# Work after each graph layer done by groups of four tiles inside the layer's own block

## The edit

The gather and the attention of a sparse layer, its rest, its elementwise work, its layer norm, the projection and the store stand in one block. The 32 tiles are taken as eight groups of four. The chunks go from narrow (eight tiles, one slot each) to wide (one tile, ten slots), and when the last tile of a group is done, one step of a three-stage pipeline runs: stage one for this group (normalise the heads; ELU in layer 1), stage two for the group before (residual sum, mean), stage three for the one before that (scale, turn, project, store). The wide chunks hold tiles 0, 1 and 2 to 4, so group 0 becomes ready after the last chunk, and group 1 two chunks ahead of it. The running maximum, sum and denominator now start from the node's own row for all tiles, and the rest comes ahead of the chunks. Biases of the projections are added by a second matmul of one row. In layer 3 the scatters of finished groups are put between the gathers, two chunks behind. ScalarE's order in the all-node attention changes as well: `take(t + 1, 1)` and `take_turned(t - 1, 0)` come one or two `sign` steps earlier.

```diff
+CHUNK_ORDER = (7, 6, 5, 4, 3, 2, 1, 0)
+GROUPS = T // 4
...
+def group_order():
+    done_at = {t: -1 for t in range(ALONE, T)}
+    for p, c in enumerate(CHUNK_ORDER):
+        for t in range(CHUNKS[c][0], CHUNKS[c][0] + CHUNKS[c][1]):
+            done_at[t] = p
+    ready = [max(done_at[t] for t in range(4 * g, 4 * g + 4)) for g in range(GROUPS)]
+    order = sorted(range(GROUPS), key=lambda g: ready[g])
+    return order, [[i for i, g in enumerate(order) if ready[g] == p] for p in range(-1, len(CHUNK_ORDER))]
...
+        chunks = [(c, *CHUNKS[c]) for c in CHUNK_ORDER]
+        _, steps_after = group_order()
+        most = max(n for _, n, _ in CHUNKS)
...
+            last_load(sp)
+            rest_sync(sp)
+            last_store(sp)
...
+            rest_gpsimd(pool)
+            for p, (c, _, n, w) in enumerate(chunks):
+                if p >= BUFFERS:
+                    pool.wait_ge(chunk_used, p - BUFFERS + 1)
                 for s in range(n * w):
                     at = first[c] + s
-                    pool.indirect_dma_start(got[c % BUFFERS][:, s, :], None, table,
+                    pool.indirect_dma_start(got[p % BUFFERS][:, s, :], None, table,
                                             bass.IndirectOffsetOnAxis(ap=ranks[:, at:at + 1].bitcast(U32), axis=0)
-                                            ).then_inc(gathered[c % BUFFERS], 16)
+                                            ).then_inc(gathered[p], 16)
...
+            for i in steps_after[0]:
+                last_scalar(act, i)
+            raise_weights(0)
+            for p in range(len(chunks)):
+                if p + 1 < len(chunks):
+                    raise_weights(p + 1)
+                for i in steps_after[p + 1]:
+                    last_scalar(act, i)
+            for i in (GROUPS, GROUPS + 1):
+                last_scalar(act, i)
...
+            own_state(V)
+            V.memset(denom[:, :, :], 1.0)
+            V.drain()
+            rest_vector(dve)
+            V.drain()
...
+                V.tensor_reduce(part_denom[:, 0:n, :], wt.rearrange("p (n w) h -> p n h w", n=n), AX.X, ALU.add)
+                V.tensor_tensor(dent, dent, keep, ALU.mult)
                 V.tensor_tensor(prod[:, 0:n * w, :].rearrange("p s (h f) -> p s h f", h=H),
-                                got[c % BUFFERS][:, 0:n * w, value_at:value_at + D].rearrange(
+                                got[p % BUFFERS][:, 0:n * w, value_at:value_at + D].rearrange(
                                     "p s (h f) -> p s h f", h=H),
                                 wt.unsqueeze(3).to_broadcast([P, n * w, H, HD]), ALU.mult)
-                V.tensor_tensor(own_prod[:, 0:n, :].rearrange("p t (h f) -> p t h f", h=H),
-                                own_rows[:, t0:t0 + n, :].rearrange("p t (h f) -> p t h f", h=H),
-                                own_wt.unsqueeze(3).to_broadcast([P, n, H, HD]), ALU.mult)
+                V.tensor_tensor(acct.rearrange("p t (h f) -> p t h f", h=H), acct.rearrange("p t (h f) -> p t h f", h=H),
+                                keep.unsqueeze(3).to_broadcast([P, n, H, HD]), ALU.mult)
                 V.drain()
                 V.engine_nop().then_inc(chunk_used, 1)
...
+            for i in steps_after[0]:
+                last_vector(dve, i)
             powers(0)
-            for c in range(len(CHUNKS)):
-                if c + 1 < len(CHUNKS):
-                    powers(c + 1)
-                products(c)
+            for p in range(len(chunks)):
+                if p + 1 < len(chunks):
+                    powers(p + 1)
+                products(p)
+                for i in steps_after[p + 1]:
+                    last_vector(dve, i)
+            for i in (GROUPS, GROUPS + 1):
+                last_vector(dve, i)
...
+def layer1_end(nc, ident, z, acc, denom, wqkv, bqkv, q, kv, kv_dram):
...
+                    nc.tensor.matmul(qkv_ps[j][:, b, 0:3 * D], z_t[i % 2][:, a * P:(a + 1) * P], w[:, :],
+                                     start=True, stop=False)
+                    last = nc.tensor.matmul(qkv_ps[j][:, b, 0:3 * D], ones[:, :], bias[:, :], start=False, stop=True)
+                last.then_inc(multiplied, 1)
...
+                V.tensor_scalar(neg[step % 2][:, :, :], four(acc, step), 0.0, None, ALU.min).then_inc(neg_ready, 1)
+                V.tensor_scalar(four(acc, step), four(acc, step), 0.0, -1.0, ALU.max, ALU.add)
+                V.drain()
+                V.tensor_tensor(four(z, step), four(z, step), four(acc, step), ALU.add)
+                V.drain()
...
+def layer2_end(nc, ident, z, acc, denom, wout, bout, w3, rdeg, root, support, support_dram):
+        def store(sp):
+            for i in range(GROUPS):
+                g = order[i]
+                sp.wait_ge(sup_ready, i + 1)
+                sp.dma_start(node_view(support_dram)[:, 4 * g:4 * g + 4, :], support[:, 4 * g:4 * g + 4, :]
+                             ).then_inc(sup_stored, 16)
+            sp.wait_ge(sup_stored, 16 * GROUPS)
+        def tensor(pe, step):
+            if step == 0:
+                pe.wait_ge(w_loaded, 48)
+                pe.wait_ge(eps_ready, 1)
+            if step < GROUPS:
+                pe.wait_ge(acc_ready, step + 1)
+                if step >= 2:
+                    pe.wait_ge(acc_t_ready, step - 1)
+                for a in range(4):
+                    last = nc.tensor.transpose(acc_ps[step % 2][:, a * P:(a + 1) * P], acc[:, 4 * order[step] + a, :],
+                                               ident[:, :])
+                last.then_inc(acc_turned, 1)
+                pe.wait_ge(acc_t_ready, step + 1)
+                if step >= 2:
+                    pe.wait_ge(mean_ready, step - 1)
+                for a in range(4):
+                    nc.tensor.matmul(out_ps[step % 2][:, a, :], acc_t[step % 2][:, a * P:(a + 1) * P], w_out[:, :],
+                                     start=True, stop=False)
+                    last = nc.tensor.matmul(out_ps[step % 2][:, a, :], ones[:, :], bias[:, :], start=False, stop=True)
+                last.then_inc(out_done, 1)
+            if step >= 2:
+                i = step - 2
+                pe.wait_ge(z_ready, i + 1)
+                if i >= 1:
+                    pe.wait_ge(z_t_ready, i)
+                for a in range(4):
+                    last = nc.tensor.transpose(z_ps[:, a * P:(a + 1) * P], z[:, 4 * order[i] + a, :], ident[:, :])
+                last.then_inc(z_turned, 1)
+                pe.wait_ge(z_t_ready, i + 1)
+                if i >= 1:
+                    pe.wait_ge(sup_ready, i)
+                for a in range(4):
+                    last = nc.tensor.matmul(sup_ps[:, a, :], z_t[i % 2][:, a * P:(a + 1) * P], w_3[:, :],
+                                            start=True, stop=True)
+                last.then_inc(sup_done, 1)
+        def scalar(act, step):
+            if step == 0:
+                act.wait_ge(eps_ready, 1)
+                nc.scalar.activation(root[:, :], rdeg, ACT.Sqrt).then_inc(rooted, 1)
+            if step < GROUPS:
+                act.wait_ge(acc_turned, step + 1)
+                if step >= 2:
+                    act.wait_ge(out_done, step - 1)
+                nc.scalar.copy(acc_t[step % 2][:, :], acc_ps[step % 2][:, :]).then_inc(acc_t_ready, 1)
+            if 0 <= step - 1 < GROUPS:
+                i = step - 1
+                act.wait_ge(mean_ready, i + 1)
+                for a in range(4):
+                    t = 4 * order[i] + a
+                    last = nc.scalar.activation(square[:, a, :], z[:, t, :], ACT.Square, bias=mean[:, t:t + 1],
+                                                accum_out=var[:, t:t + 1])
+                last.then_inc(squared, 1)
+                act.wait_ge(squared, i + 1)
+                nc.scalar.activation(four(dev, i), four(var, i), ACT.Sqrt, scale=1.0 / D, bias=eps[:, :]
+                                     ).then_inc(dev_ready, 1)
+            if step >= 2:
+                i = step - 2
+                act.wait_ge(z_turned, i + 1)
+                if i >= 2:
+                    act.wait_ge(sup_done, i - 1)
+                nc.scalar.copy(z_t[i % 2][:, :], z_ps[:, :]).then_inc(z_t_ready, 1)
+                act.wait_ge(sup_done, i + 1)
+                if i == 0:
+                    act.wait_ge(rooted, 1)
+                for a in range(4):
+                    t = 4 * order[i] + a
+                    last = nc.scalar.activation(support[:, t, :], sup_ps[:, a, :], ACT.Identity, scale=root[:, t:t + 1])
+                last.then_inc(sup_ready, 1)
...
+            if step < GROUPS:
+                heads = four(acc, step).rearrange("p t (h f) -> p (t h) f", h=H)
+                inverse = four(denom, step)
+                V.reciprocal(inverse, inverse)
+                V.drain()
+                V.tensor_tensor(heads, heads, inverse.rearrange("p t h -> p (t h)").unsqueeze(2).to_broadcast(
+                    [P, 4 * H, HD]), ALU.mult).then_inc(acc_ready, 1)
```

(150 more changed lines are left out.)

534 lines of the change are left out of this document (268 added, 266 removed).

## The computation

```python
# 4096 nodes, 128 features, a sparse adjacency (about 3 entries in a row with the diagonal)
x = _layernorm(x + _L0_gnn_ref(x, adj, ...))      # top-p attention over all nodes, two steps
x = _layernorm(x + _L1_gnn_ref(x, adj, W, a))
x = _layernorm(x + _L2_gnn_ref(x, adj, adj, Wqkv, bqkv, Wout, bout, graph_bias))
x = _layernorm(x + _L3_gnn_ref(x, adj, W))

def _L1_gnn_ref(h, adj, W, a):                    # 4 heads of 32
    hp = (h @ W).reshape(n, H, FH)
    e = leaky_relu(s[:, :, None] + d[:, None, :], 0.2)
    attn = softmax(where(adj > 0, e, -inf), axis=2)
    return elu(einsum('hij,jhf->ihf', attn, hp).reshape(n, H * FH))

def _L2_gnn_ref(x, adj, mask, Wqkv, bqkv, Wout, bout, graph_bias):
    q, k, v = split(x @ Wqkv + bqkv, 3)
    scores = einsum('hnd,hmd->hnm', qh, kh) * SCALE + graph_bias * adj
    attn = softmax(where(adj == 0, -1e9, scores))
    return merge_heads(einsum('hnm,hmd->hnd', attn, vh)) @ Wout + bout

def _L3_gnn_ref(x, adj, W):
    A_hat = adj + eye;  d_inv_sqrt = A_hat.sum(1) ** -0.5
    return relu((d_inv_sqrt[:, None] * A_hat * d_inv_sqrt[None, :]) @ (x @ W.T))
```

## The kernel as it stood

| | us |
|---|---|
| median of 3 runs | 3079.93 (3079.25 to 3083.25) |
| the profiled execution | 3074.09 |
| its span in the trace | 3072.3 |
| busy over the span: PE / DVE / ACT / POOL | 1832.7 / 2175.0 / 1338.8 / 1361.9 |
| last 512.3 us of the span (from 2560 us): busy PE / DVE / ACT / POOL | 53.76 / 258.49 / 36.61 / 209.19 |

### Profiler output for the unedited kernel

The page is one execution under the profiler, slowest core; times in us unless marked ns, Lnnn a source line. Parts: engine busy times, 40 slices in busy tenths (PEclk is TensorE's granted clock), DMA queues, the critical chain, the costliest instruction groups (busy, mean ns, idle before and its releaser), DMA issues. The chain is left out here.

```text
span 3072.3 us, 39978 instructions
## 1 busy us (share of the span) xinstructions
PE 1832.7 (60%) x12784; PEld 1516.3 (49%) x12784; DVE 2175.0 (71%) x5966; ACT 1338.8 (44%) x2082; POOL 1361.9 (44%) x850
## 2 busy tenths in 40 slices
PE   3778678888888679999999998332111520301100
PEld 3778536666666548888888887212101410301100
DVE  3898857787788558888888886468888335656433
ACT  1433358888888536666676665121110320100100
POOL 0000028766787406666666545661111435073264
PEclk9999889999999889999999999656555655655555
DMA  8999700000000022223332232410000131131110
GB/s 289 424 423 424 289 1 5 4 6 4 6 7 6 6 82 80 91 93 93 93 93 86 93 95 78 55 50 2 1 2 1 38 78 38 29 112 42 41 48 27
DMA packets 96377, 263.81 MB, mean 86 GB/s; under 512 B 22144, under 2 KB 57408, under 8 KB 83616
## 3 DMA queue, kind: packets, MB, share of 16 engines
q1 hardware_dynamic: 78752, 230.73, 21.5%
q0 software_dynamic: 17408, 30.46, 3.9%
HBM read 241.51 MB, written 19.63 MB: 85 GB/s over the span
## 5 line engine op out<-in xcount | busy, mean ns | idle before, releaser
L1530 POOL TENSOR_TENSOR l_prob<-l_prob,l_logit 128x1024 f32<-128x1024 f32 x256 | 599.3, 2362 | 592.2 <-ACT l_logit L1550 586.9
L1653 PE MATMUL l_acc_ps<-rows,l_turned 128*128 128x129 f32 x4096 | 571.5, 287 | 50.4 <-ACT l_turned L1559 50.4
L1653 PEld LDWEIGHTS l_acc_ps<-rows,l_turned 128*128 128x128 f32 x4096 | 526.0, 201 | 66.6 <-ACT l_turned L1559 66.6
L1559 ACT ACTIVATE l_turned<-l_turn_ps 128x512 f32<-128x512 f32 x512 | 301.0, 603 | 259.2 <-PE l_turn_ps L1642 259.0
L1706 DVE MAX8 l_cand<-l_logit 128x8 f32<-128x128 f32 x2048 | 402.3, 277 | 10.3 <-ACT l_logit L1542 4.6
L1642 PE MATMUL l_turn_ps<-unit_matrix,l_prob 128*128 128x128 f32 x2048 | 319.8, 286 | 80.7 <-POOL l_prob L1530 77.2
L1642 PEld LDWEIGHTS l_turn_ps<-unit_matrix,l_prob 128*128 128x128 f32 x2048 | 245.4, 147 | 157.1 <-POOL l_prob L1530 111.5
L168 PE MATMUL nb_r_ps<-rows,nb_adj_t 128*128 128x129 f32 x2048 | 253.2, 287 | 113.7 <-DMA nb_adj_t<-adj_tiles 113.7
L168 PEld LDWEIGHTS nb_r_ps<-rows,nb_adj_t 128*128 128x128 f32 x2048 | 248.1, 202 | 118.6 <-issue 58.7
L1569 ACT ACTIVATE l_prob<-l_logit,l_neg_top 128x1024 f32<-128x1024 f32 x256 | 292.9, 1149 | 19.6 <-DVE l_neg_top L1714 19.6
L1629 PE MATMUL l_logit_ps<-k_t,q_t 64*128 64x512 f32 x1024 | 275.2, 636 | 11.7 <-ACT l_logit L1542 8.7
(11 more groups left out here) (345 smaller groups left out, 3024.5 us busy)
## 6 DMA issues: line engine op xcount, KB each, us to landing
adj_rows<-adj SPq DMA_DIRECT2D x32, 2048.0 KB, 19.2
nb_adj_t<-adj_tiles SPq DMA_DIRECT2D x64, 1024.0 KB, 14.9
l_adj_t<-adj_tiles SPq DMA_DIRECT2D x128, 512.0 KB, 3.9
xa_dram<-l_out_tile SPq DMA_DIRECT2D x64, 64.0 KB, 3.7
kv_dram<-kv SPq DMA_DIRECT2D x1, 4096.0 KB, 12.3
hp_dram<-fl_hp SPq DMA_DIRECT2D x8, 272.0 KB, 2.4
hp<-hp_dram SPq DMA_DIRECT2D x1, 2176.0 KB
zx_dram<-rows SPq DMA_DIRECT2D x1, 2048.0 KB, 8.6
```

The costliest lines, as they stand in the source:

```text
L1530: nc.gpsimd.tensor_tensor(p[:, wide(c)], p[:, wide(c)], mask[:, wide(c)], ALU.mult).then_inc(kept_ready, 1)
L1559: nc.scalar.activation(turned[g % 2][:, :], turn_ps[g % 2][:, :], ACT.Relu, scale=-1.0 if g // 2 < signs else 1.0).then_inc(turn_copied, 1)
L1653: last = nc.tensor.matmul(acc_ps[:, :], turned[g % 2][:, a * P:(a + 1) * P], rows[:, 4 * g + a, :], start=(g == 0 and a == 0), stop=(g == ...
```

## A guess before measuring

The prediction took a chain that leaves POOL idle in the sparse layers as the bound there. From 3079.9 us it took 139 saved, 10 given back and 5 for ScalarE's order: 2946 us, range 2915 to 2978 us.

## On the chip

Change in run time: -2.6%.

The changed kernel takes 3001.12 us (median of 4 runs, 2999.28 to 3005.05) against 3080.2 us for the kernel before in the same runs: ratio 0.9743, with a 95% interval from 0.9726 to 0.976. It is faster by 79 us, where 134 us were forecast, and its time lies above the stated range.

What follows compares the result with a forecast made beforehand.

Steps and rivals of the forecast that it cites:

- the regrouping: Sparse layers: less POOL idle time saves 62 + 51 + 26 = 139 us, with 10 us given back.
- what bounds the stage: Sparse layers: no engine's busy time but a chain; POOL gathers, then idles for the next table, 239.5 us in all.
- 44 forecast: Ahead of layer 3's gathers: POOL's idle time falls from 95.1 us to an estimated 44 us, saving 51 us.
- 12 forecast: Layer 3: scatters move between gathers, groups 0 and 1 stay behind; POOL idles about 12 us instead of 38.4.
- the term of layer 1: Ahead of layer 2's gathers: POOL's idle time falls from 106.0 us to an estimated 44 us, saving 62 us.
- four to eight matmuls of 0.296 us: Last steps behind layers 1 and 2: price of matmuls per group, beside copies of 0.586 us, within about 20 us.
- The terms of that sum: Behind layers 1 and 2: 2 us landing, 13 last chunks, about 20 last steps, 9 store, barrier and first gather; 44 each.
- the order in the all-node attention: All-node attention: PE's 50.4 us wait for ACT's turned block shortens, exponentials start later; 0.1 us per tile, 5 us gained.
- The strongest case for a slower kernel: All-node attention: ACT order delays the third mask, POOL and PE wait; 2.2 us per tile eats 134 us; slower 0.02.
- The 10 us that the prediction gave back: Sparse layers: denser DVE work lags the gathers and slows their issue, costing 10 us.

## Afterwards

### Why the prediction missed the size of the gain

The forecast was 2946 us, 134 us under the kernel before, and the changed kernel took 3001 us, 79 us under it. The main cause of the shortfall is the projection behind the first sparse layer: POOL (GpSimd) stood idle for 116.7 us there, where 44 were forecast, because TensorE and ScalarE needed 19.3 us for each group of four tiles and the gathers only 11.7. The 79 us have two parts that add. ScalarE's new order in the all-node attention is worth 25 to 28 us: the kernel before with this order alone took 3053.6 instead of 3079.8 us, and the changed kernel with the old order took 3028.7 instead of 3001.1 us. The regrouping of the sparse layers is worth 53 us: the changed kernel with the old order took 3028.7 us against 3082.0 us of the kernel before beside it. The forecast had 129 us for the regrouping (139 saved, 10 given back) and 5 us for the order. In the traces of the two kernels POOL's idle times come to 55 us of gain: 10.7 lost behind layer 1, 44.4 and 27.0 won behind layers 2 and 3, and 5.9 lost behind the last scatter.

**Right: what bounds the stage.** The prediction read the sparse layers as a chain in which GpSimd gathers at a fixed pace and then stands idle for everything behind the layer. That held: the 71 gathers of layers 1 and 2 took 93 to 101 us from the first to the last in both kernels, and behind layer 2 and layer 3 the idle time fell about as forecast, from 95.1 to 50.7 us (44 forecast) and from 38.4 to 11.4 us (12 forecast).

**Wrong: the term of layer 1.** The prediction gave layer 1 the same 44 us as layer 2, so 62 us saved, and measured were 116.7 us of idle time, 10.7 us more than the 106.0 before. This is the step that failed, and it was mis-sized by 73 us. The estimate summed only what comes after the last chunk and took for granted that all earlier groups are done by then. It did not set the work of one group against the time in which a chunk arrives. It also priced a group at four to eight matmuls of 0.296 us, a mean from a dense stretch of matmuls of 128 columns mostly at the full clock, and left the bias matmuls out. A group behind layer 1 holds TensorE for 13.7 us: four tiles, each with a matmul of 384 columns and a second one for the bias, 1.575 us each, and 1.1 us of turning. TensorE then waits 5.6 us for ScalarE. That makes a ring of 19.3 us per group (ScalarE waits for TensorE's products, and TensorE for ScalarE's next copy), while the gathers (94 us for eight groups) would allow 11.7, and the groups pile up: five of the eight were projected after the last gather had started. With the bias matmuls left out and the results taken out of PSUM (the memory that matmuls write to) a step later the idle time was 45.6 us, close to the forecast's 44. The terms of that sum can be read in this kernel's trace: 2.8 us for landing, 9.6 for the last chunks, 24.2 for the last steps and 9.0 for store, barrier and first gather, where the prediction had 2, 13, 20 and 9. So the sum for the path behind the last chunk was sound, within 4 us in each term; that nothing else would still be waiting there was not.

**The cause has three parts, each shown by a run.**
- The second matmul. The old kernel added the bias in the pass by which VectorE took the projection out of PSUM, which cost TensorE nothing. The new one multiplies a row of ones by the bias row. A matmul over one row took as long as one over 128 rows (0.497 and 0.501 us per instruction at 128 columns). Leaving these matmuls out behind layer 1 (q, k and v then lack their bias) brought 3001 down to 2937 us. The Trainium skill says the same in "TensorE: Matmul & The Clock Gate", section "Why this matters for your kernels": a single matmul over 32 rows takes the time of one over 128. By that rule a bias row is a full matmul, and this case's trace agrees. Here it cost more than that: between one-row and full matmuls in turn the weight loads started only with their matmul, and a step of 384 columns took 1.575 us, where it took 1.28 us at the same granted clock of 0.50 with all matmuls over 128 rows and the loads running ahead. That is 0.3 us on each of the eight steps of a group.
- The clock. The projection before ran in one dense stretch at a granted clock of 0.96 (1.0 is 2.4 GHz, 0.50 is 1.2 GHz), and a group of four tiles, turning included and without bias matmuls, took TensorE 3.27 us instead of 13.7. With one-row matmuls between the full ones the clock stayed at 0.50 even where TensorE was busy 38.65 of 40 us. With the same number of matmuls and columns, but the bias spread over 128 rows, the steps started at 1.44 and 1.28 us and went down to 0.65 us inside each group, the clock reached 0.91 in a stretch in which TensorE was busy 16.14 of 20 us, and the kernel took 2960 instead of 3001 us. So 41 us come from the single row and not from the number of matmuls. They hold both effects, the loads and the clock: of the 5.6 us that a group's matmuls got shorter, about 2.2 belong to the loads and 3.4 to the clock (an estimate from the steps of 1.575, 1.28 and 0.65 us). Whether the clock stayed low for the rows themselves or for the pauses that the loads make between the matmuls, no run separates. The same page and section of the Trainium skill advises to keep TensorE busy without a break to reach the higher clock. Here busy time as the profile counts it did not bring it, and the measurement decides: with one-row matmuls in every second place TensorE was busy for 38.65 of 40 us at 0.50.
- The in-order queue of ScalarE. Its copies of q and kv stand behind the end of the group's matmuls (5.45 us of waiting each), and the exponentials that VectorE needs for the next chunk stand behind the copies. VectorE waited 47.5 us in total for attention weights in this layer. With the copies moved one step later, and TensorE's work untouched, that wait fell to 1.1 us, the ring shortened from 19.3 to 14.4 us and the kernel took 2963 us.

The gains alone are 64 us (bias matmuls left out), 41 (bias over 128 rows) and 38 (later copies). They do not add, because all three are links of one ring: without bias matmuls the clock rises in part of each group (0.79 on average in the last 20 us of the projection), and ScalarE's place hardly counts any more (2937 us, and 2931 us with the later copies as well, of which only about 2 us show against the kernel before beside each).

**Why layer 2 escaped.** This is read from the trace, and no run tested it. Layer 2 has the same one-row bias matmuls and mostly the same low clock (0.50 up to 2830 us), but its products have 128 columns, not 384. TensorE was busy 79.1 us for its eight groups, 9.9 us for each, under the pace of the gathers (101 us, 12.7 for each); behind layer 1 it was 13.7 us for each group before any wait.

**Wrong in size: the order in the all-node attention.** The prediction gave it 5 us (0.1 us for each of 64 tile rounds), with the argument that the later exponentials take most of it back. They took nothing back that shows in the time: 25 to 28 us came out, about 0.4 us for each round. In the code the same operations of ScalarE stand ahead of the exponentials in both orders, and VectorE's wait for the last exponential of a round fell from 98.8 to 78.3 us in all, which speaks against a later start. The wait of TensorE for turned blocks had 50.4 us before and 14.6 us after: 36 us less waiting, beside 25 to 28 us less time, so the larger part of this wait, which stood in the profile by name, was on the critical path. The strongest case for a slower kernel, that POOL's masks come later and TensorE waits for them, showed as 77.2 to 79.2 us of waiting over the whole stretch, 2 us over 64 rounds. The prediction's price for it was also a little off: 134 us over 64 rounds is 2.1 us for each, and not 2.2.

**Contention.** The 10 us that the prediction gave back for denser work of VectorE did not appear at the gathers of layers 1 and 2: 93.8 and 101.4 us from the first to the last start, against 93.1 and 101.5 before. In the last layer 6 us more passed between the last scatter and the end of the span (10.6 against 4.7 us); the cause of that stays open.

### What to carry to other kernels

When a stage is to be hidden behind loads, work out the time of every engine per chunk and set it against that of the loads before summing the tail, and take a matmul's price from a stretch like the one it will stand in: here it was 0.296 us in a dense stretch and 0.501 us between the gathers. A pipeline that falls behind can give back all that it hides. A bias row cost TensorE a whole matmul and 0.3 us on its neighbour, so add it where the result leaves PSUM, or look whether TensorE has the time. On an engine with an in-order queue, put what other engines wait for ahead of what itself waits for them: here moving two copies was worth 38 us, and moving two operations ahead of one other in the large stage 26 us, with no work removed.

### What the runs showed of the hardware that was not expected

Busy TensorE did not mean a high clock. With every second matmul over one row the granted clock was 0.50 through 40 us in which TensorE was busy for 38.65; with the same matmuls over 128 rows it was 0.91 through 20 us in which it was busy for 16.14; with the one-row matmuls left out, four tiles were projected in 2.85 us instead of about 6.3 us at the end of the stage.

One-row matmuls among full ones also kept the weight loads from running ahead. At a granted clock of 0.50 the load started with its matmul and a step of 384 columns took 1.575 us; with all matmuls over 128 rows the load started 0.64 us ahead and the step took 1.28 us. So part of what the profile counts as busy time of TensorE was, by these rows, a wait for weights. A kernel here paid for a small matmul three times: for its own time, for the loads of its neighbours and for their clock.
